# Two-layer graph kernel: the first MLP product as a row pair, pick constants in PSUM, scalars copied by ScalarE

### Which function is being tuned?

```python
h = relu(layernorm(x));  x = x + segment_sum(h[src] * edge_weight[:, None], dst)
h = relu(layernorm(x))
# layer 1
hid = relu(edge_attr_32 @ W1 + b1)                       # (E, 64)
w_000, w_011, w_101, w_110 = (hid @ W2 + b2).reshape(E, 4, 8, 8)
s_e, v_e = h[src, :8], h[src, 8:].reshape(E, 8, 3)
sh0, sh1 = edge_attr_4[:, 0], edge_attr_4[:, 1:4]
m0 = a * (einsum('ei,eio->eo', s_e * sh0, w_000) + c * einsum('eim,em,eio->eo', v_e, sh1, w_110))
m1 = a * (einsum('ei,em,eio->eom', s_e, sh1, w_011) + einsum('eim,eio->eom', v_e * sh0, w_101))
x = x + segment_sum([m0, m1], dst) + self_interaction(h)
```

### What was edited?

`hidden` was one product with 64 rows (two blocks of 32 features on a block-diagonal `w1`) and 320 columns. It becomes two products of 64 rows and 160 columns each, on rows 0 to 63 and 64 to 127 of the array, into two banks; `ft` is laid out for it in 128 partitions with 160 columns. The constants `iota` and `rows` in PSUM move from the bank of the picks to that of the window sums, where layer 1 doesn't overwrite them, and `make_pick1` reads `rows` there instead of in SBUF, behind a wait for the window sums. ScalarE copies the eight scalars of each row of `z` to a contiguous tile, and the first product of `products` reads that.

```diff
-        hidden_ps = [w_ps[:, q, 2, 0:HALF] for q in range(2)]
-        iota_ps, rows_ps = hp_ps[:, 0:WIN], hp_ps[:, WIN:WIN + GB]
+        hidden_ps = [w_ps[:, q, 1:3, 0:HALF // 2] for q in range(2)]
+        iota_ps = sc_ps[:, MUL * PC:MUL * PC + WIN]
+        rows_ps = sc_ps[:, MUL * PC + WIN:MUL * PC + WIN + GB]
...
-        w1_sb = sb("w1_sb", [2 * D, P])
+        w1_sb = sb("w1_sb", [P, P])
-        ft_sb = sb("ft_sb", [2 * D, R1, HALF])
+        ft_sb = sb("ft_sb", [P, R1, HALF // 2])
+        scalars = sb("scalars", [P, 2, G, MUL])
...
             def relu_hidden(q):
-                return nc.scalar.activation(hid[:, q], hidden_ps[q], ACT.Relu, bias=b1_sb[:])
-
-            def scale_rows(n, r, q, before_last=lambda: None):
+                return nc.scalar.activation(hid[:, q].rearrange("p (h e) -> p h e", h=2), hidden_ps[q], ACT.Relu, bias=b1_sb[:])
+
+            def scale_rows(n, r, q, selection=lambda: None):
+                selection()
+                nc.scalar.activation(scalars[:, q], z[:, r].rearrange("p g (i c) -> p g i c", c=4)[:, :, :, 0], ACT.Copy
+                                     ).then_inc(scalars_ready, 1)
                 for u in range(G):
-                    if u == GT:
-                        before_last()
                     last = nc.scalar.activation(coef[:, q, u, :, 1:5], z[:, r, u, :].rearrange("p (i c) -> p i c", c=4),
                                                 ACT.Copy, scale=sh_sb[:, r, u, 0:1])
...
             def hidden(r, q):
-                return pe.matmul(hidden_ps[q], w1_sb[:], ft_sb[:, r, :], start=True, stop=True)
+                for h in range(2):
+                    rows = slice(h * HID, (h + 1) * HID)
+                    mm = pe.matmul(hidden_ps[q][:, h], w1_sb[rows, :], ft_sb[rows, r, :], start=True, stop=True)
+                return mm
...
+                dve.wait_ge(scalars_ready, n + 1)
                 dve.wait_ge(wts_ready, ready)
                 nc.vector.tensor_tensor(p011[:], wts[:, :, 2 * MUL:3 * MUL].rearrange("p (g o) i -> p g o i", g=G),
-                                        z_g[:, :, :, 0].unsqueeze(2).to_broadcast([P, G, MUL, MUL]), ALU.mult
+                                        scalars[:, q].unsqueeze(2).to_broadcast([P, G, MUL, MUL]), ALU.mult
...
-                nc.vector.tensor_tensor(pick1[t], rows_sb[:].unsqueeze(2).to_broadcast([P, GB, P]),
+                nc.vector.tensor_tensor(pick1[t], rows_ps.unsqueeze(2).to_broadcast([P, GB, P]),
                                         key1[:, t].unsqueeze(1).to_broadcast([P, GB, P]), ALU.is_equal
...
                     if on_pe(r) and (s is None or s < S - R1):
+                        if s is None or s >= 2:
+                            dve.wait_ge(sum1_ready, n - 1)
                         make_pick1(b, r, s)
```

More of the change, by code:

```diff
@@ L211, in gnn_two_layers @@
             sem(n) for n in ("hidpre_ready", "hid_ready", "wts_ready", "wts_used"))
-        coef_ready, hot1_ready, near_ready = (sem(n) for n in ("coef_ready", "hot1_ready", "near_ready"))
+        scalars_ready, coef_ready, hot1_ready, near_ready = (
+            sem(n) for n in ("scalars_ready", "coef_ready", "hot1_ready", "near_ready"))
         prod_step, msg1_ready, sum1_ready, sum1_reduced, acc1_done = (
@@ L1145 @@
     w1 = a["L1_gnn_W1"]
-    w1_2 = np.zeros((2 * D, P), w1.dtype)
-    w1_2[:D, :HID], w1_2[D:2 * D, HID:] = w1, w1
+    w1_2 = np.zeros((2, 2 * D, P), w1.dtype)
+    w1_2[:, :D, :HID], w1_2[:, D:2 * D, HID:] = w1, w1
     b1_2 = np.concatenate([a["L1_gnn_b1"], a["L1_gnn_b1"]])[:, None]
@@ L1175 @@
         "ft": a["edge_attr_32"].reshape(S, 2 * G, P // 2, D)[:, [0, 1, 2, 3, 8, 4, 5, 6, 7, 9]].reshape(
-            S, 2, HALF, D).transpose(0, 1, 3, 2).reshape(S, 2 * D, HALF),
-        "w1_2": w1_2, "b1_2": b1_2, "w2_2": w2_2, "si_mat": si_mat.reshape(JG * D, JG * D),
+            S, 2, 2, HALF // 2, D).transpose(0, 2, 1, 4, 3).reshape(S, 4 * D, HALF // 2),
+        "w1_2": w1_2.reshape(4 * D, P), "b1_2": b1_2, "w2_2": w2_2, "si_mat": si_mat.reshape(JG * D, JG * D),
         "iota": np.tile(np.arange(WIN, dtype=np.float32), (P, 1)),
```

### What does the profiler show before the change?

The page is one execution under the profiler, slowest core; times in us unless marked ns, Lnnn a source line. Parts: engine busy times, 40 slices in busy tenths (PEclk is TensorE's granted clock), DMA queues, the critical chain, the costliest instruction groups (busy, mean ns, idle before and its releaser), DMA issues.

```text
span 7051.6 us, 194332 instructions
## 1 busy us (share of the span) xinstructions
PE 6736.5 (96%) x56990; PEld 3591.1 (51%) x56990; DVE 5381.4 (76%) x12314; ACT 2674.8 (38%) x10841; POOL 5215.7 (74%) x5373
## 2 busy tenths in 40 slices
PE   5999999999999999996999999999999999999998
PEld 2555555555555555553555555555555555555554
DVE  5666666666666666665999999999999999999997
ACT  1222222222222222224544544554554454454455
POOL 5777777777777777775777777777777777777775
PEclk9999999999999999997999999999999999999998
DMA  3111111111111111111121111112211111111211
GB/s 71 28 27 27 27 27 27 27 27 28 27 27 27 27 28 27 27 27 38 34 34 34 34 34 34 34 34 34 34 34 34 34 34 34 34 34 34 34 34 29
DMA packets 734942, 226.06 MB, mean 32 GB/s; under 512 B 483881, under 2 KB 732153, under 8 KB 734536
## 3 DMA queue, kind: packets, MB, share of 16 engines
q1 hardware_dynamic: 564834, 138.30, 10.0%
q0 software_dynamic: 170080, 87.42, 9.4%
HBM read 220.00 MB, written 5.12 MB: 32 GB/s over the span
## 4 chain that ended last, share of the span: by engine, by line
PE 42%; POOL 26%; issue 16%; DVE 7%; ACT 4%; DMA 2%; DVEq 1%; POOLq 1%; ACTq 0%; SPq 0%
POOL z L403 26%; PE hp_ps L732 13%; PE w_ps L676 7%; PE w_ps L598 6%; PE w_ps L666 6%; PE sc_ps L692 4%; PE w_ps L680 3%; DVE prod L1041 2%; ACT coef L523 2%; ACT near L543 1%; PE w_ps L672 1%; PE sc_ps L698 1%; DVE squares L1077 1%; DMA z<-h_table,idx 1%; DVEq L880 1%
## 5 line engine op out<-in xcount | busy, mean ns | idle before, releaser
L403 POOL DMA_INDIRECT z<-h_table,idx x5315 | 5183.5, 975 | 1711.8 <-issue 1658.4
L598 PE MATMUL w_ps<-stage,prod 128*128 128x416 bf16 x15000 | 2745.0, 339 | 204.1 <-DVE z L915 113.0
L598 PEld LDWEIGHTS w_ps<-stage,prod 128*128 128x128 bf16 x15000 | 1418.8, 98 | 1318.1 <-issue 162.7
L474 ACT ACTIVATE z<-z,ew_sb 128x32 f32<-128x32 f32 x3125 | 733.0, 309 | 2398.6 <-DMA z<-h_table,idx 2245.0
L732 PE MATMUL hp_ps<-stage,squares 128*128 128x416 bf16 x7440 | 1417.3, 340 | 13.1 <-DVE stage L1106 13.1
L895 DVE TENSOR_TENSOR prod<-hp_ps,feat 128x1024 bf16<-128x1024 f32 x625 | 765.2, 1225 | 669.6 <-DMA feat<-key_table 656.1
L732 PEld LDWEIGHTS hp_ps<-stage,squares 128*128 128x128 bf16 x7440 | 677.3, 98 | 769.7 <-issue 139.1
L517 ACT ACTIVATE hid<-w_ps,b_sb 128x320 f32<-128x320 f32 x625 | 329.6, 527 | 1864.5 <-PE w_ps L666 1864.5
L1037 DVE TENSOR_TENSOR prod<-w_ps,coef 128x960 f32<-128x960 f32 x625 | 716.1, 1146 | 69.8 <-ACT coef L523 66.7
L523 ACT ACTIVATE coef<-z,sh_sb 128x32 f32<-128x32 f32 x3125 | 723.1, 309 | 3.9 <-DMA z<-h_table,idx 3.9
L543 ACT ACTIVATE near<-iota_sb,rel_sb 128x32 f32<-128x32 f32 x3125 | 723.1, 309 | 0.0
(11 more groups left out here) (88 smaller groups left out, 4861.9 us busy)
## 6 DMA issues: line engine op xcount, KB each, us to landing
z<-h_table,idx POOLq DMA_INDIRECT x5315
ft_sb<-in_ft SPq DMA_DIRECT2D x625, 80.0 KB
feat<-key_table SPq DMA_DIRECT2D x625, 64.0 KB
idx<-in_src_t SPq DMA_DIRECT2D x1250, 2.5 KB, 1.6
dst_sb<-key_table SPq DMA_DIRECT2D x310, 64.0 KB, 2.9
ew_sb<-in_ew_t SPq DMA_DIRECT2D x625, 2.5 KB
sh_sb<-in_sh_t SPq DMA_DIRECT2D x625, 10.0 KB
h_table<-big SPq DMA_DIRECT2D x10, 312.5 KB
```

The source lines that it names most:

```text
L403: pool.indirect_dma_start(z[:, r, u, :], None, rows, bass.IndirectOffsetOnAxis(ap=idx[:, r, u:u + 1], axis=0)).then_inc(z_in[r], 16)
L474: last = nc.scalar.activation(z[:, r, u, :], z[:, r, u, :], ACT.Copy, scale=ew_sb[:, r, u:u + 1])
L598: mm = pe.matmul(fold_ps[:, k, 0:NC * D], pick[k][:, blk, :], parts[:, t, :, blk, :], start=(blk == 0 and t == 0), stop=(blk == GB - 1 and ...
```

### What were the times without the change?

| what | value |
|---|---|
| median of three runs | 7047.61 us |
| profiled execution, device time | 7053.48 us |
| its span | 7051.6 us |
| PE busy | 6736.5 us (96%) |
| VectorE (DVE) busy | 5381.4 us (76%) |
| ScalarE (ACT) busy | 2674.8 us (38%) |
| GpSimd (POOL) busy | 5215.7 us (74%) |
| PE / DVE / ACT / POOL busy in 5400 to 6200 us (layer 1) | 795.37 / 732.11 / 398.74 / 604.97 us of 800 |

### Did it help?

The kernel now needs 1.4% less time.

The changed kernel takes 6952.65 us (median of six runs, 6951.01 to 6954.13), the kernel before 7049.37 us in runs beside it: ratio 0.9863, 95% interval [0.985, 0.9875], which is 97 us less. The forecast was 6905 us with a range of 6865 to 6985 us: the direction and the range held, the size did not quite. Of 142 us forecast, 97 came.

The account below looks back on a forecast made before the run. Three almost equally full engines were taken to bound layer 1; after relief the slowest, GpSimd or VectorE at 5.65 us, plus friction gives 5.70. 625 times 0.24 us is 150 off 7047.6, 142 kept: 6905 us, range 6865 to 6985.

Parts of the forecast that it names:

- TensorE's shorter hidden product: Layer 1, TensorE: two paired passes of 160 columns need 0.40 to 0.46 us instead of 0.73, leaving 5.6 us a supertile.
- almost equally full: Layer 1 before the change: TensorE busy 795 of 800 us, GpSimd 5.94 us and VectorE nearly 5.8 us a supertile.
- VectorE needs nearly 5.8 us: Layer 1 before the change: VectorE is busy 5.44 us a supertile, with 0.32 us of issue before its first product.
- The product on contiguous scalars: VectorE's first product in layer 1: from 720 to 472 ns, minus 0.25 us, leaving VectorE 5.55 to 5.65 us.
- the ScalarE loop: Hidden, relu, coef, products, hidden: gains a copy of about 0.25 us, paid by the shorter hidden product; stays near 5.55 us.
- the friction: Layer 1, between the four engines: takes a supertile from the slowest engine's 5.65 us to 5.70 us.
- it never pauses: GpSimd in layer 1 before the change: 4.5 gathers at 998 ns plus 0.32 us between them fill 5.94 us a supertile.
- The mechanism: A gather overlapping VectorE's pick with both inputs in SBUF takes 2.06 us, not 0.95; one input in PSUM prevents stretching.

### Why was the prediction right in direction and range, and its gain too large?

**The main cause of the gain is TensorE's shorter hidden product.** Before, TensorE set the pace: its lines led the chain of waits, and the distance between hidden products without a wait was 5.89 us of the 5.94 us that a supertile took (chain of the kernel before: start, length, what):

```profile
5023.99 0.73 PE w_ps L666 x2
5029.88 0.73 PE w_ps L666 x2
```

With the row pair alone the kernel took 6968.0 us, 79 us less than before, of the whole change's 97 us; with everything but the row pair it took 7052.2 us against 7047.2 us before, no gain. The prediction had TensorE, VectorE and GpSimd almost equally full and each in need of relief; these two runs show that one of them set the pace. The product was expected to fall from 0.73 us to between 0.40 and 0.46 us; it fell to 0.47 us where TensorE ran without a wait, as the chain of the kernel with the copy moved ahead shows at a supertile of 5.63 us (start, length, what):

```profile
5026.60 0.47 PE w_ps L684 x4
5027.07 2.21 PE hp_ps L751 x12
...
5032.23 0.47 PE w_ps L684 x4
```

**"VectorE needs nearly 5.8 us" was right.** With the row pair alone the chain of waits runs through VectorE's operations and a supertile takes 5.81 us; it takes the same with the pick's constants in PSUM, where gathers aren't stretched. That is why a saving of 0.26 us on TensorE moved a supertile by only 0.13 us.

**The product on contiguous scalars came as forecast, but it was booked where it doesn't count.** It fell from 720 to 483 ns (472 expected), yet copy and product together brought about 15 us, or 0.024 us a supertile. The strided read shown here (one element of every 16 bytes, 728 ns against 483 ns for the same 320 products) agrees with the Trainium skill, page "SBUF — State Buffer", in the note on cachelines under "Door 1: The DMA port swizzle": lines are of 16 bytes, and each access that crosses to a new one pays. The same note calls a stride of 4 fp32 free; counted as a step of four elements, the 728 ns differ from it.

**The step that fell short is the ScalarE loop and the friction.** The prediction closed ScalarE's loop over hidden, relu, coef, products and the next hidden, put it at 5.55 us, and said that the shorter hidden product paid for the copy; it then took the slowest engine's 5.65 us plus 0.05 us of friction, 5.70 us. A supertile takes 5.78 us. In the chain of the changed kernel the stretch from a hidden product to the end of its products is only 5.24 us, but the path doesn't close there: it goes on from products to VectorE's read of the picked rows in `select_group1`, from there to TensorE's next picks and only then to the next hidden product. Two supertiles of six take that way, in 11.44 us; the other four take 23.26 us and run through `coef` once and then through VectorE's own operations. VectorE's shortened product isn't in the 11.44 us. The copy is in the chain in two supertiles of six, at 0.16 us each: worked out over 625 supertiles that is 33 us. Moving the copy behind the one-hot rows, off this path, brought the time from 6952.7 to 6916.5 us, 36 us less. Doing it twice brought 7004.8 us, 52 us more, where `coef` stood in the chain more often (161 times in 409 supertiles against 137 in 415). So 36 of the 45 us that are missing from the forecast are the copy's place; no run accounts for the rest. A wait at this edge was to be seen before: TensorE's weight loads for the picks waited 110 us of 3000 for VectorE's read of the picked rows (who, for whom, us in total, times, longest):

```profile
PEld hp_ps L732 <- DVE squares L1077: 110.4, 252, 0.4
```

**GpSimd was a limit in waiting, not one at work.** The prediction said that it never pauses, and took that for being full. It did pause before, by up to 1.6 us where 0.30 us is usual between two gathers; without such pauses 4.5 gathers of 998 ns and 305 ns between them would have taken 5.86 us, not 5.94. With the row pair alone and gathers still stretched (986 ns on average) it was idle for no longer than 0.3 us at a time, yet the kernel ran at 5.81 us a supertile and nobody waited for gathered rows. The constants in PSUM gave nothing there: the time was 6968.0 us both with and without them. They matter once VectorE is quicker as well: with row pair and copy but the constants in SBUF, the kernel took 7107.7 us, VectorE waited 176 us for gathered rows within 2800 us, and gathers took 1044 ns on average. The mechanism was read rightly: a gather that starts during VectorE's pick, the operation that makes the one-hot matrices, ends 0.82 us after it if both inputs of the pick are in SBUF, and takes its usual 0.95 us if one is in PSUM. The Trainium skill, page "SBUF — State Buffer", section "SBUF: two separate sides", has VectorE and GpSimd share one port pair that a VectorE operation with two SBUF inputs can hold for its whole length, though only against a GpSimd operation that reads SBUF; the trace agrees for the pick (1.84 and 2.06 us against 0.95), and its rows name `idx`, a tile in SBUF, as an input of the gather. No run shows more of the cause than that.

### What carries over to other kernels?

When three engines are within a few per cent of each other (here TensorE 5.89, GpSimd 5.86 and VectorE 5.81 us a supertile), shortening one exposes the next, and after that a loop of hand-overs through all of them: add up every loop over all its edges, buffer reuse too, and ask of each saved or added operation whether it lies in that loop. Work that is handed to an idle engine is free only off that engine's path; its place in the order is worth as much as its length. An engine without pauses isn't yet the limit: look whether anyone waits for what it makes.

### What did the runs show that was not expected?

Two parts that look harmless were a loss with the third left out: with the row pair and the constants in SBUF, adding the copy and the shorter product took the kernel from 6968.0 to 7107.7 us, 140 us slower, although VectorE had less to do. What VectorE's pick costs GpSimd isn't fixed: with the same operations the stretch of the gathers was 0.19 us a supertile in one kernel and 0.45 us in the other. That a gather that starts during the pick ends 0.82 us after it was the same in both. What differed was the start: within 0.2 us of the pick's start 133 times in 198 picks in the slow kernel, and never in 206 picks in the other.
